# Linear attention: Q with tokens on the partitions, denominators as sums along rows

### What does this kernel compute?

```python
src = layernorm(x)                                   # no gain
q, k, v = src @ Wq + bq, src @ Wk + bk, src @ Wv + bv  # 16 heads of 64
Q, K = elu(q) + 1, elu(k) + 1
KV = einsum('bshd,bshm->bhdm', K, v)                 # sum over all tokens
Z = 1 / (einsum('bshd,bhd->bsh', Q, K.sum(axis=1)) + 1e-6)
o = einsum('bshd,bhdm,bsh->bshm', Q, KV, Z)
x1 = layernorm(src + o @ Wo + bo) * g1 + be1
u = layernorm(x1 + gelu(x1 @ W1 + b1) @ W2 + b2) * g2 + be2
xa = x + u
out = xa + layernorm(xa) @ weight.T + pooled(layernorm(xa)) @ disha
```

### What was edited?

Q is projected with tokens on the partitions, one tile at a time and five tiles behind K and V. VectorE adds the bias over 128x1024 elements from PSUM (ScalarE did that before) and takes the minimum and maximum; Q is stored to HBM as rows. In pass 2 a Q tile is loaded with its tokens on the partitions; VectorE multiplies it by the sums of K (the same row on all partitions), sums along rows over each head's 64 elements, inverts 16 numbers per token, and scales Q. Two transposing DMAs per pair of tiles then turn it for the product with M. The denominator matmuls, their copies on ScalarE and the wide reciprocals are gone. The transposed source has two buffers where it had three. Between the passes the last five Q tiles are projected around the building of M, the last of them within pass 2, and M's 16 pieces leave PSUM 12 by ScalarE and 4 by VectorE (6 and 10 before).

```diff
-        def q_exp(sc, n):
-            c = n % NCH
-            sc.wait_ge(a_q, n + 1)
-            if n >= 2:
-                sc.wait_ge(a_qt, n - 1)
-            sc.activation(eq[n % 2][:, :], q_bank(n), AF.Exp, bias=bqc[:, c:c + 1])
-            sc.activation(zq[n % 2][:, :], q_bank(n), AF.Identity,
-                          bias=bq1c[:, c:c + 1]).then_inc(a_qe, 1)
-
-        def q_store(eng, g, h):
-            eng.wait_ge(a_qt, NCH * g + 4 * (h + 1))
-            for u in range(2):
-                eng.dma_start(qt_d[2 * g + u][:, :, 4 * h:4 * h + 4, :],
-                              qst[h][:, 2 * u:2 * u + 2, :, :]).then_inc(s_qst[h], 16)
+        def q_exp(sc, t):
+            sc.wait_ge(a_qz, t + 1)
+            if t >= 1:
+                sc.wait_ge(a_qt, t)
+            if t == T - LAG:
+                sc.wait_ge(f_kr, 1)
+            sc.activation(eq(t)[:, :], zfq[:, :], AF.Exp, bias=-1.0).then_inc(a_qe, 1)
+
+        def q_store(eng, t):
+            eng.wait_ge(a_qt, t + 1)
+            eng.dma_start(q_d[t], qn[t % 2][:, :]).then_inc(s_qst[t % 2], 16)
...
+            for t in range(5, T):
                 k_exp(t)
-                if 5 <= t < T - 1:
-                    q_exp(sc, 2 * (t - 4))
+                q_exp(sc, t - LAG)
                 v_out(t)
-                if t == 4:
-                    q_exp(sc, 0)
-                if t < T - 1:
-                    q_exp(sc, 2 * (t - 4) + 1)
-
-        def q_out(v, n):
-            g, c = n // NCH, n % NCH
-            v.wait_ge(a_qe, n + 1)
-            if c % 4 == 0 and g >= 1:
-                v.wait_ge(s_qst[c // 4], 32 * g)
-            v.scalar_tensor_tensor(qst[c // 4][:, :, c % 4, :],
-                                   eq[n % 2][:, :].rearrange("p (u s) -> p u s", u=4), 1.0,
-                                   zq[n % 2][:, :].rearrange("p (u s) -> p u s", u=4),
-                                   ALU.min, ALU.max).then_inc(a_qt, 1)
-
+                if t + 3 < T:
+                    rstd(t + 3)
+                q_store(sc, t - LAG)
...
+        def q_in(v, t):
+            v.wait_ge(a_q, t + 1)
+            if t == 0:
+                v.wait_ge(a_bq, 1)
+            else:
+                v.wait_ge(a_qt, t)
+            v.tensor_tensor(zfq[:, :], psS[:, :], bq1b[:, :], ALU.add).then_inc(a_qz, 1)
+
+        def q_out(v, t):
+            v.wait_ge(a_qe, t + 1)
+            if t >= 2:
+                v.wait_ge(s_qst[t % 2], 16 * (t // 2))
+            elif t == 0:
+                v.wait_ge(a_kb, 4)
+            v.scalar_tensor_tensor(qn[t % 2][:, :], eq(t)[:, :], 1.0, zfq[:, :], ALU.min,
+                                   ALU.max).then_inc(a_qt, 1)
...
-            for t in range(4, T):
-                if 5 <= t < T - 2:
-                    norm(t + 2)
+            k_in(4)
+            k_out(4)
+            stats(7)
+            x_be2(4)
+            x_be2(5)
+            v.wait_ge(s_bq, 16)
+            v.tensor_scalar(bq1b[:, :], bq1b[:, :], 1.0, None, ALU.add).then_inc(a_bq, 1)
+            for t in range(5, T):
                 k_in(t)
+                if t == 5:
+                    norm(7)
+                    x_be2(6)
+                    x_be2(7)
+                elif t < T - 2:
+                    x_be2(t + 2)
                 k_out(t)
-                if t < T - 1:
-                    q_out(v, 2 * (t - 4))
+                q_in(v, t - LAG)
+                if t + 3 < T:
+                    stats(t + 3)
+                q_out(v, t - LAG)
+                if t + 3 < T:
+                    norm(t + 3)
                 if t == T - 2:
...
-        def q_proj(te, n):
-            g, c = n // NCH, n % NCH
-            if n in (QL + 1, QL + 2):
-                te.wait_ge(a_vb, T)
-            elif n >= QL + 3:
-                te.wait_ge(a_qe, n - 2)
-            elif n >= 2:
-                te.wait_ge(a_qe, n - 1)
-            elif n == 1:
+
+        def q_half(te, t, nh):
+            g, lo = t // 4, (t % 4) * P
+            if t == 0 and nh == 0:
+                te.wait_ge(s_wq, 16 * NCH)
                 te.wait_ge(a_ev, 6)
+            elif nh == 0:
+                te.wait_ge(a_qz, t)
             for w in range(NCH):
-                ii = te.matmul(q_bank(n), wq_v[:, w, c * P:(c + 1) * P], srcT[g % 3][:, w, :],
-                               start=(w == 0), stop=(w == NCH - 1))
-            ii.then_inc(a_q, 1)
+                ii = te.matmul(sbank[nh], srcT[g % 2][:, w, lo:lo + P],
+                               wq_v[:, w, nh * HALF:(nh + 1) * HALF], start=(w == 0),
+                               stop=(w == NCH - 1))
+            if nh == 1:
+                ii.then_inc(a_q, 1)
+
+        def q_proj(te, t):
+            q_half(te, t, 0)
+            q_half(te, t, 1)
...
-                if t < T - 1:
-                    q_proj(te, 2 * (t - 4))
+                q_proj(te, t - LAG)
                 te.wait_ge(a_vb, t)
                 proj(t, psV, wv_v, a_v)
-                if t < T - 1:
-                    q_proj(te, 2 * (t - 4) + 1)
                 kv_sum(te, t - 1)
...
         def attn(te, j, sub, nh, bank):
             for c in range(NCH):
-                ii = te.matmul(bank, qbuf(j)[:, sub, c, :],
+                if c == 0 and nh == 0:
+                    te.wait_ge(s_qt[sub], 16 * (j + 1))
+                ii = te.matmul(bank, qT[sub][:, c, :],
                                m_v[:, c, nh * HALF:(nh + 1) * HALF], start=(c == 0),
                                stop=(c == NCH - 1))
             ii.then_inc(b_at, 1)
...
-        def den(te, j, k, bank, done):
-            for c in (2 * k, 2 * k + 1):
-                lo = 256 * (c % 2)
-                ii = te.matmul(bank[:, lo:lo + 256].rearrange("p (u s) -> p u s", u=2),
-                               ksb[:, c, :], qbuf(j)[:, :, c, :], start=(c % 2 == 0),
-                               stop=(c % 2 == 1))
-            ii.then_inc(done, 1)
-
-        def den_out(sc, j, k, bank):
-            sc.wait_ge(b_den, 4 * (j - 1) + k + 1)
-            if k >= 2:
-                sc.wait_ge(b_qh, 4 * (j - 1) + k - 1)
-            elif j >= 3:
-                sc.wait_ge(s_out[1], 16 * (j - 2))
-            sc.activation(ring(j, k), bank, AF.Identity, bias=EPS_Z).then_inc(b_de, 1)
-
-        def q_hat(v, j, k, z, done):
-            pair = qbuf(j)[:, :, 2 * k:2 * k + 2, :].rearrange("p u c s -> p c u s")
-            v.tensor_tensor(pair, pair, z.rearrange("p (c u s) -> p c u s", c=2, u=2),
-                            ALU.mult).then_inc(done, 1)
-
-        def q_scale(v, j, k):
-            n = 4 * (j - 1) + k + 1
+        def q_load(sy, j, sub):
+            sy.dma_start(q_raw(j, sub)[:, :], q_d[2 * j + sub]).then_inc(s_qn[sub], 16)
+
+        def q_turn(sy, j, sub):
+            sy.wait_ge(b_qh, 2 * j + sub + 1)
+            if sub == 1:
+                sy.wait_ge(s_qt[0], 16 * (j + 1))
+            sy.dma_start_transpose(qT[sub][:, :, :], q_raw(j, sub)[:, :]).then_inc(s_qt[sub], 16)
+
+        def q_den(v, j, sub, k, n, prod):
+            v.tensor_reduce(zh[sub][:, k:k + n], prod.rearrange("p (h d) -> p h d", d=DH),
+                            mybir.AxisListType.X, ALU.add).then_inc(b_den, 1)
+
+        def q_scale(v, j, sub, done):
+            n, q = 2 * j + sub + 1, q_raw(j, sub)
+            v.wait_ge(b_den, done)
+            v.tensor_scalar(zh[sub][:, :], zh[sub][:, :], EPS_Z, None, ALU.add).then_inc(b_de, 1)
             v.wait_ge(b_de, n)
-            v.reciprocal(ring(j, k), ring(j, k)).then_inc(b_rc, 1)
+            v.reciprocal(zh[sub][:, :], zh[sub][:, :]).then_inc(b_rc, 1)
+            zb = bass.AP(zh[sub].tensor, zh[sub].offset, [list(zh[sub].ap[0]), [1, H], [0, DH]])
+            qh = q.rearrange("p (h d) -> p h d", d=DH)
             v.wait_ge(b_rc, n)
-            q_hat(v, j, k, ring(j, k), b_qh)
-
+            v.tensor_tensor(qh, qh, zb, ALU.mult).then_inc(b_qh, 1)
+
+        def q_tile(v, j, sub):
+            v.wait_ge(s_qn[sub], 16 * (j + 1))
+            q = q_raw(j, sub)
+            if j == 1:
+                if sub == 1:
+                    v.wait_ge(b_den, 3)
+                else:
+                    v.wait_ge(a_qt, T)
+                v.tensor_tensor(pr1[:, :], q[:, :], ksr[:, :], ALU.mult).then_inc(b_pr, 1)
+                v.wait_ge(b_pr, sub + 1)
+                q_den(v, 1, sub, 0, H, pr1)
+                q_scale(v, 1, sub, sub + 3)
+            else:
+                n = 4 * (j - 2) + 2 * sub
+                prod = [home(j, 1)[:, HALF:D], nTf]
+                if j == 2:
+                    v.wait_ge(s_qt[1], 32)
+                else:
+                    v.wait_ge(s_out[1], 16 * (j - 2))
+                if sub == 1:
+                    v.wait_ge(b_den, 4 + n)
+                for h in range(2):
+                    v.tensor_tensor(prod[h], q[:, h * HALF:(h + 1) * HALF],
+                                    ksr[:, h * HALF:(h + 1) * HALF], ALU.mult).then_inc(b_pr, 1)
+                for h in range(2):
```

(171 more changed lines are left out.)

256 lines of the change are left out of this document (75 added, 181 removed).

### Where does the old version spend its time?

The page is one execution under the profiler, slowest core; times in us unless marked ns, Lnnn a source line. Parts: engine busy times, 40 slices in busy tenths (PEclk is TensorE's granted clock), DMA queues, the critical chain, the costliest instruction groups (busy, mean ns, idle before and its releaser), DMA issues.

```text
span 1525.1 us, 26470 instructions; the slowest of 8 cores (1522.0 to 1525.4 us)
## 1 busy us (share of the span) xinstructions
PE 1483.0 (97%) x9066; PEld 888.1 (58%) x9240; DVE 975.4 (64%) x1084; ACT 516.7 (34%) x927; POOL 411.8 (27%) x400
## 2 busy tenths in 40 slices
PE   5999999999998999999999999999999999999998
PEld 2444444444565666666666666666666666666664
DVE  4676666667775657666758576665767585766245
ACT  2344444445432323232322323232323233232222
POOL 3222332332554222313222222222131222222110
PEclk9999999999999999999999999999999999999999
DMA  9869889979862212213132312222221223121221
GB/s 195 196 174 215 189 197 181 211 161 236 153 144 67 77 56 84 66 60 89 50 83 50 91 49 77 56 84 56 70 77 52 88 56 91 50 76 53 59 57 55
DMA packets 141024, 157.52 MB, mean 103 GB/s; under 512 B 94688, under 2 KB 102880, under 8 KB 140896
## 3 DMA queue, kind: packets, MB, share of 16 engines
q1 hardware_dynamic: 119568, 123.06, 27.9%
q0 software_dynamic: 14112, 25.70, 12.6%
q10 hardware_dynamic: 7216, 7.08, 1.4%
HBM read 117.53 MB, written 41.94 MB: 105 GB/s over the span
## 4 chain that ended last, share of the span: by engine, by line
PE 92%; DMA 2%; DVE 2%; issue 2%; ACT 1%; POOL 1%; DVEq 0%; ACTq 0%; POOLq 0%; SPq 0%
PE psH L1420 29%; PE psY L1398 27%; PE psY L617 13%; PE psS L716 7%; PE psS L899 7%; PE psS L588 6%; DMA arena<-Wv 2%; PE psH L596 1%; PE psS L806 1%; PE psY L1621 1%; POOL arena L360 0%; POOL arena L768 0%; DVE arena L1034 0%; ACT arena L381 0%; POOL arena L362 0%
## 5 line engine op out<-in xcount | busy, mean ns | idle before, releaser
L1420 PE MATMUL psH<-arena 128*128 128x256 bf16 x4096 | 531.7, 273 | 1.1 <-DVE arena L1106 1.1
L1398 PE MATMUL psY<-arena 128*128 128x512 bf16 x1880 | 494.5, 379 | 8.4 <-ACT arena L1315 1.7
L1315 ACT ACTIVATE arena<-psH,arena 128x256 bf16<-128x256 f32 x512 | 242.2, 473 | 758.3 <-PE psH L1420 756.3
L1420 PEld LDWEIGHTS psH<-arena 128*128 128x128 bf16 x4096 | 401.0, 98 | 144.0 <-issue 1.8
L1398 PEld LDWEIGHTS psY<-arena 128*128 128x128 bf16 x2000 | 195.7, 98 | 130.2 <-issue 3.7
L827 DVE RECIPROCAL arena<-arena 128x512 f32<-128x512 f32 x60 | 200.8, 3346 | 58.0 <-ACT arena L817 58.0
L617 PE MATMUL psY<-arena 128*128 128x512 bf16 x917 | 208.7, 379 | 2.1 <-DVE arena L518 0.7
L617 PEld LDWEIGHTS psY<-arena 128*128 128x128 bf16 x944 | 91.0, 98 | 105.2 <-issue 1.1
L768 POOL TENSOR_TENSOR arena<-arena 128x1024 f32<-128x1024 f32 x32 | 68.4, 2140 | 230.6 <-ACT arena L763 116.7
L711 POOL TENSOR_TENSOR arena<-arena 128x1024 f32<-128x1024 f32 x32 | 68.1, 2129 | 217.1 <-ACT arena L706 217.1
L337 POOL TENSOR_TENSOR arena<-arena 128x1024 f32<-128x1024 f32 x29 | 67.6, 2332 | 203.0 <-DVE arena L524 202.5
(11 more groups left out here) (139 smaller groups left out, 1290.3 us busy)
## 6 DMA issues: line engine op xcount, KB each, us to landing
arena<-x SPq DMA_DIRECT2D x64, 512.0 KB, 4.8
xb_s<-arena SPq DMA_DIRECT2D x32, 512.0 KB, 5.8
arena<-W POOLq DMA_DIRECT2D x64, 256.0 KB, 6.8
arena<-xb_s SPq DMA_DIRECT2D x32, 512.0 KB, 3.3
out<-arena SPq DMA_DIRECT2D x31, 512.0 KB, 2.9
arena<-qt_s SPq DMA_DIRECT2D x16, 512.0 KB, 3.3
qt_s<-arena ACTq DMA_DIRECT2D x26, 256.0 KB, 8.5
arena<-WfT SPq DMA_DIRECT2D x16, 256.0 KB, 4.9
```

What stands on the lines that cost most here:

```text
L1315: sc.activation(h_buf(n)[:, :], hbank[n % 2], AF.Gelu, bias=b1c[:, c:c + 1]).then_inc(b_g, 1)
L1398: ii = te.matmul(ybank[k], h_buf(n)[:, (k // 2) * P:(k // 2 + 1) * P], w2_v[c][:, (k % 2) * HALF:(k % 2 + 1) * HALF], start=(c == 0), stop ...
L1420: ii = te.matmul(hbank[n % 2], w1_v[c // NCH][:, w, (c % NCH) * P:(c % NCH + 1) * P], x1T[i % 2][:, w, :], start=(w == 0), stop=(w == NCH ...
```

### How fast was the old version?

| | |
|---|---|
| profiled execution | 1527.26 us, span of the slowest core 1525.4 us |
| TensorE matmul busy | 1483.0 us (97%) |
| VectorE busy | 975.4 us (64%) |
| ScalarE busy | 516.7 us (34%) |
| GpSimd busy | 411.8 us (27%) |
| chain that ended last | TensorE 92%, DMA 2%, VectorE 2%, issue 2%, ScalarE 1%, GpSimd 1% |
| VectorE, bias added to K's projection (128x1024, from PSUM) in pass 1 | 1.22 us each |
| transposing DMA (84 of them) | 3.1 us from issue to landing |

### What happened to the run time?

The kernel now needs 2.4% more time.

The changed kernel takes 1570.12 us (median of 4 runs, 1551.49 to 1572.61), the kernel before 1527.78: a ratio of 1.0238, 95% interval 1.0124 to 1.0352. It is slower, and the prediction of 1520.0 us, faster, was wrong. In the profiled execution cores 0 and 1 ran at a granted clock near 0.81 (1.00 is full speed) from about 450 to 630 us and took some 20 us longer than the others; two more of the four runs have a pair of cores with the same mean clock, 0.97, and the same delay.

The account below looks back on a forecast made before the run. The prediction took TensorE to bound the kernel in both passes, at full clock. It summed 1527.2 - 13.2 (denominator products gone) + 6 (net, between the passes) = 1520.0 us, range 1512.0 to 1531.0.

Parts of the forecast that it names:

- The denominator matmuls are worth 0.22 us a pair, 13.2 us: Pass 2: removing 60 pairs of denominator products from TensorE, 0.22 us each, saves 13.2 us.
- VectorE has room for one more addition per tile in pass 1: Pass 1: an extra 1.22 us addition per tile raises VectorE from 65.7 to about 78 us of 100; TensorE stays full.
- The way that was named as the strongest to a slower kernel: Pass 1: VectorE's in-order queue delays TensorE 0.7 us in 27 tiles, 19 us more, giving 1539 us; slower had chance 0.14.
- The hand-over costs 6 us net: Between the passes: 7 us more idle, partly offset by denominator and key-sum matmuls moved there, costs 6 us net.
- 7 us more idle time: Before the first FFN matmul: a moved Q tile, a longer VectorE/ScalarE chain, GpSimd, row sum and transposing DMA add 7 us idle.

Follow-up runs that it names:

- the second hold: Changed kernel with plain DMAs and W1's third quarter held, plus W1's last four fourth-quarter pieces held until the second pair's second Q tile is turned: 1534.4 us, ratio 1.0041.

### Why was the prediction wrong?

**The main cause.** The kernel is slower because TensorE idles in the hand-over from pass 1 to pass 2, mostly for the new DMAs that turn Q, which land late while weights are loaded, and because its clock falls in that idle time. On a core that is otherwise undisturbed, the stretch from the last K'V sum to the first FFN matmul grew from 35.0 to 54.7 us, and 10.9 us of that is one wait for one such DMA. It landed in 15.3 us, where 3.1 us is the usual time. The longer stretch is 19.6 us, and 5.0 us more are lost in a second wait of the kind in the first FFN pair, against the 13.2 us that pass 2 gave back. With the clock, about 10 us by an estimate, this makes the core 19.8 us slower than the slowest one before. The kernel is about 24 us slower in the run in which no pair of cores stayed at a clock of 0.81 (1551.5 against 1527.8 us); on the other cores the first wait is up to 13.4 us and the second up to 7.4. Some 20 us more of the median of 1570.1 come from such a pair, and why is open (below).

**The denominator matmuls are worth 0.22 us a pair, 13.2 us: right.** A pair of tiles takes 69.38 us where it took 70.26, 0.88 us less, and four times 0.22 is 0.88.

**VectorE has room for one more addition per tile in pass 1: right.** It is busy for 75.5 us of 100 (forecast 78, before 65.7), and TensorE stays full. The way that was named as the strongest to a slower kernel, VectorE holding TensorE up in pass 1, did not happen.

**The hand-over costs 6 us net: this step failed.** The prediction counted 7 us more idle time, from the longer chain through VectorE, ScalarE and GpSimd, less the matmuls that go there. That chain is there and is about as long as thought: the waits for VectorE and ScalarE up to the first FFN matmul (1.94, 0.19, 2.76, 0.44, 4.62 and 1.38 us) make 11.3 us on that core, against 3.0 before, so 8.3 more, and the denominators and sums of K that went there are 1.7 us (four times 0.22, and 0.81). What failed is the DMA's place in the sum: the prediction named a transposing DMA as a link of that chain, but gave no term to its landing late, although the hand-over is where the weights of pass 2 are loaded, and none to the clock. Two terms were missing, and one was a little too small:

1. The DMA waits, 10.9 and 5.0 us. With a plain DMA of the same bytes in place of each transposing one, the waits were 6.3 and 2.3 us on the slowest core and the kernel took 1536.3 and 1538.1 us, against 1526.6 for the kernel before made plain in the same way. When, on top of that, GpSimd issued the loads of the third quarter of W1, a weight matrix of the FFN, only after the late DMA had landed, that DMA took 2.5 us on the slowest core and not 10.7, the first wait was gone and the kernel took 1532.4 us. So with plain DMAs the loads in flight hold the DMA up, and not its own queue's loads, which stayed ahead of it. About half of the first wait goes away with the transposing kind itself. That the loads make this half as well is not shown: the trace has eight loads of 256 KB issued from 373.5 us, the DMA at 376.0 us and the DMA engines' share at 1.15, but no run measured the held loads with the transposing DMAs in place. The Trainium skill's page "DMA: Bandwidth & Descriptors" says in "Queues, rings and completion order" that each DMA engine takes turns between the queues that have work for it, a packet at a time; a landing of 10.7 us for a plain DMA among the loads, against 2.5 us without, agrees with that.

2. The clock, about 10 us (an estimate, from the sum below). Behind the waits TensorE ran for a while at about half speed: in one execution eight matmuls of 128x512 took 3.57 us on a core with a mean granted clock of 0.62 in that stretch and 1.89 us on a core with 1.00. With plain DMAs and the loads held, 43 products that nobody reads were put into the three largest remaining waits, and the kernel went from 1532.4 to 1526.9 us; more work made it 5.5 us faster, because the granted clock stayed at or near 1.00, its level of 2.4 GHz, instead of falling towards 1.2 GHz. In the changed kernel itself, with the long DMA waits, it costs more than these 5.5 us by that estimate. The Trainium skill's page "TensorE: Matmul & The Clock Gate" says in "What's actually happening" that the half rate is the default and activity lifts it; these runs agree.

3. The chain, 8.3 us more idle time and not 7. Of this 1.5 us is one VectorE instruction on the path, which took 2.82 us beside an addition on GpSimd and 1.28 us before.

The Q tile that was moved into pass 2 is no loss by itself, for its 3.5 us left the hand-over; but it was projected right behind the waits, at the lower clock, in 5.0 us (414.75 to 419.70 us).

**The sum again.** From the last K'V sum to the end, the undisturbed core took 19.8 us more than the slowest one before (1190.2 against 1170.3). The waits make 8.3 us for VectorE and ScalarE, 10.9 and 5.0 for the two DMAs; the work that is gone makes 13.2 in pass 2 and 1.7 in the hand-over. That is 9.3 us, and the 10.5 us that are missing are the estimate for the clock. Five blocks of matmuls show 8.8 of them directly: 6.50 us where 3.62 is usual, 3.00 for 1.89, 3.57 for 1.91, the moved tile's 5.0 for 3.5, and 3.57 for 1.89 behind the second DMA wait. The other small waits behind the first FFN matmul are 2.4 us both before and after.

With the loads held and the gaps filled, the changed kernel with plain DMAs took 1526.9 us, a ratio of 0.9999 to the kernel before (0.9990 to 1.0008): even without the first DMA wait and most of the low clock the change only breaks even. On core 5 its hand-over was then 41.0 us against 35.0, the moved tile's 3.5 us came on top in pass 2 and the second DMA wait was still 2.8, together 12.3 of the 13.2 us.

**What stays open.** In three of the four runs a pair of cores had a mean clock of 0.97 and took some 20 us longer; the trace of one shows it at 0.81 for about 180 us behind the second wait. No run could tell whether the wait sets it off. Core 0 fell behind a second wait of 5.2 us, while core 2 of the same execution was back at 1.00 soon behind one of 5.7 us, and the kernel before with plain DMAs, which has no such wait, has an execution of 1572.0 us with a pair of cores at a mean clock of 0.96. So the wait is at least not enough, and a fall can come without it.

### What carries over to other kernels?

A saving spread over a loop has to be set against the hand-over in front of it: there, count every DMA that TensorE will wait for, price it with the loads that are in flight at that moment and not by its usual time, and see which load can wait. An idle gap of TensorE could cost more than its length here, since the matmuls behind it ran at a lower clock (3.57 us for 1.89); where the gap can't be closed, other work put into it can pay, even work that nobody needs (5.5 us here). Holding one load back moves the next one too: the second hold took a DMA wait away and made another wait of 5.3 us.

### What did the runs show of the hardware?

VectorE can stand still for GpSimd in the middle of an instruction. The minimum and maximum of the last Q tile, 1.22 us elsewhere, took 5.58 us on core 1 of the changed kernel and ended 1.1 us after GpSimd's run of additions and DMA issues had ended; on the other seven cores it took 5.18 to 5.87 us and ended 1.1 us behind GpSimd as well:

```profile
429.00 5.58 DVE L446 SCALAR_TENSOR_TENSOR arena<-arena 128x1024 bf16<-128x1024 bf16 x1 [6.12 <-ACT arena L367]
```

```profile
429.02 1.29 POOL L1197 TENSOR_TENSOR arena<-arena 128x512 bf16<-128x512 f32 x1
430.23 1.10 POOL L1211 DMA_DIRECT2D arena<-W  x2
431.34 2.15 POOL L693 TENSOR_TENSOR arena<-arena 128x1024 f32<-128x1024 f32 x1
```

GpSimd worked from 429.02 to 433.49 us, and 433.49 and 1.22 are 434.71, where the record of 5.58 us ends at 434.58. The Trainium skill's page "SBUF — State Buffer" has this in "SBUF: two separate sides": VectorE and GpSimd share a pair of ports that one instruction holds to its end while the other is blocked; for a VectorE instruction with two inputs from SBUF, as this one, it says so against a GpSimd instruction that reads SBUF. The trace agrees with it. VectorE got no turn between GpSimd's instructions either, over more than 4 us; no run took it apart. The same shows on TensorE's path in the hand-over, where a VectorE instruction took 2.82 us beside an addition on GpSimd and 1.28 us before.
